# The bias line of an attention layer formed on 128 partitions and stored from all of them

## What was changed

The embedding reaches the chip with each head's column repeated 8 times (32x128, 16 KB instead of 2), so the product gives every line on 8 partitions. ScalarE copies all 128 partitions, and the store writes two copies from each partition instead of 16 from each of 16. What arrives in the scratch, its size and its place are the same, and so is the order of all steps.

```diff
+LINE_COPIES = HEADS // SKEW
...
-            emb = eb("emb", [BUCKETS, HEADS])
+            emb = eb("emb", [BUCKETS, P])
...
-            line = hT[0:HEADS, :, :].rearrange("p t f -> p (t f)")[:, 0:REL]
+            line = hT[:, :, :].rearrange("p t f -> p (t f)")[:, 0:REL]
...
-            sp.dma_start(d["line"], line.unsqueeze(1).broadcast_to([HEADS, P // SKEW, REL])).then_inc(line_stored, 16)
+            sp.dma_start(d["line"].rearrange("h (c n) r -> (h c) n r", n=LINE_COPIES), line.unsqueeze(1).broadcast_to([P, LINE_COPIES, REL]))\
+              .then_inc(line_stored, 16)
...
-                    pe.matmul(bank[0:HEADS, 0:REL], emb[:, :], onehot, start=True, stop=True)\
+                    pe.matmul(bank[:, 0:REL], emb[:, :], onehot, start=True, stop=True)\
...
-                    act.activation(line, bank[0:HEADS, 0:REL], ACT.Copy).then_inc(read.sem, 1)
+                    act.activation(line, bank[:, 0:REL], ACT.Copy).then_inc(read.sem, 1)
...
-        "emb": lay(L1_attn_emb_weight),
+        "emb": np.repeat(lay(L1_attn_emb_weight), P // HEADS, axis=1),
```

## The computation

```python
def _L1_attn_ref(x, emb_weight, qkv_w, o_w):      # x: [16, 256, 128]
    qkv = (x @ qkv_w.T).reshape(B, S, 3, 16, 64)
    ...
    bias = emb_weight[_rel_buckets(S)]             # [32, 16] by [q, k] -> [q, k, 16]
    bias = bias.transpose(2, 0, 1)[None]           # one [256, 256] matrix for each head
    scores = jnp.einsum('bhqd,bhkd->bhqk', q, k) * scale + bias
    attn = jax.nn.softmax(scores, axis=-1)
    a = jnp.einsum('bhqk,bhkd->bhqd', attn, v)
    return a.transpose(0, 2, 1, 3).reshape(B, S, 1024) @ o_w.T

x = layernorm(x + _L0_attn_ref(x, ...))            # windows of 64 keys and 16 memory keys
x = layernorm(x + _L0_ffn_ref(x, ...))             # fp4 quantise and dequantise
x = layernorm(x + _L1_attn_ref(x, ...))
x = layernorm(x + _L1_ffn_ref(x, ...))             # 16 experts, 8 taken, and a shared one
```

## The kernel as it stood

| | |
|---|---|
| time before, median of 3 runs | 204.14 us (203.64 to 204.39) |
| profiled execution: span of its slowest core | 201.2 us (the eight: 199.5 to 201.2) |
| granted TensorE clock, both dies | 1.000 |
| PE, PEld, DVE, ACT, POOL busy | 94%, 79%, 82%, 72%, 40% |
| chain that ended last | PE 66%, DVE 13%, ACT 8%, DMA 4%, POOL 4% |
| DMA queue of SyncE | 11232 packets, 17.10 MB, 35.6% of 16 engines |

### Its profile

One profiled execution on the slowest core, in us unless ns is written; L12 is line 12 of the kernel. 1 busy time (PEld: TensorE's weight loads), 2 busy tenths in 40 slices (PEclk: granted clock), 3 DMA queues, 4 the chain that ended last, 5 costly groups with the idle time before them and its releaser, 6 DMA issues.

```text
span 201.2 us, 5251 instructions; the slowest of 8 cores (199.5 to 201.2 us)
## 1 busy us (share of the span) xinstructions
PE 189.1 (94%) x1840; PEld 159.7 (79%) x1840; DVE 164.2 (82%) x581; ACT 144.2 (72%) x401; POOL 80.7 (40%) x110
## 2 busy tenths in 40 slices
PE   7858999999999989899998999999999999999991
PEld 6747887899679987667685967877675999999990
DVE  1459999898999679989999889898892598769863
ACT  3366776856797505899769899969999477756752
POOL 3069313592252341620001200743313756958740
PEclk9999999999999999999999999999999999999999
DMA  5898000899914942004000000170405900391000
GB/s 109 176 226 184 2 5 3 95 153 270 203 23 110 192 136 105 0 0 119 3 2 0 3 0 0 28 249 3 156 7 123 297 0 0 54 325 48 3 28 26
DMA packets 11258, 17.43 MB, mean 87 GB/s; under 512 B 1632, under 2 KB 8416, under 8 KB 11232
## 3 DMA queue, kind: packets, MB, share of 16 engines
q1 hardware_dynamic: 11232, 17.10, 35.6%
HBM read 16.27 MB, written 0.82 MB: 85 GB/s over the span
## 4 chain that ended last, share of the span: by engine, by line
PE 66%; DVE 13%; ACT 8%; DMA 4%; POOL 4%; issue 2%; SPq 1%; DVEq 0%; ACTq 0%; POOLq 0%
PE shared L742 6%; PE shared L608 5%; ACT e L1011 5%; PE outs L727 4%; PE shared L610 4%; PE shared L609 4%; PE scores L799 4%; DMA ident_x<-in_ident_x 4%; PE turned L709 4%; PE turned L815 3%; PE outs L834 3%; DVE e L1155 3%; PE scores L685 2%; PE shared L767 2%; DVE e L1167 2%; PE turned L897 2%
## 5 line engine op out<-in xcount | busy, mean ns | idle before, releaser
L1011 ACT ACTIVATE e<-e,neg_max 128x256 f32<-128x256 f32 x64 | 31.6, 505 | 0.0
L974 ACT ACTIVATE pT<-turned 128x512 f32<-128x512 f32 (+1 forms) x48 | 25.9, 592 | 3.5 <-PE turned L815 3.2
L1386 POOL TENSOR_TENSOR h_lo<-pT,h_hi 128x256 fp32r<-128x256 f32 x31 | 22.4, 740 | 7.9 <-ACT h_hi L1056 7.7
L1155 DVE CUSTOM_DVE_ANT_0 e<-scores,bias 128x256 f32<-128x256 f32 x64 | 23.3, 419 | 2.4 <-PE scores L799 2.3
L608 PE MATMUL shared<-xT_hi,w_hi 128*128 128x256 f32 x64 | 20.0, 312 | 2.2 <-ACT kT L957 1.7
L1167 DVE TENSOR_SCALAR e<-e,inv_sum 128x256 f32<-128x256 f32 x64 | 19.9, 353 | 1.1
L799 PE MATMUL scores<-kT,qT 64*128 64x256 f32 x128 | 18.1, 401 | 0.9 <-DVE neg_max L1155 0.9
L1361 POOL TENSOR_TENSOR experts_lo<-raw,experts_hi 128x384 fp32r<-128x384 f32 x9 | 8.8, 1010 | 24.4 <-ACT experts_hi L943 24.4
L609 PE MATMUL shared<-xT_lo,w_hi 128*128 128x256 f32 x64 | 18.0, 282 | 0.0
L610 PE MATMUL shared<-xT_hi,w_lo 128*128 128x256 f32 x64 | 18.0, 281 | 0.0
L1356 POOL TENSOR_TENSOR e<-e,inv_sum 128x320 f32<-128x320 f32 x16 | 11.1, 722 | 16.2 <-DVE inv_sum L1144 16.2
(11 more groups left out here) (219 smaller groups left out, 567.8 us busy)
## 6 DMA issues: line engine op xcount, KB each, us to landing
bias<-line_scratch SPq DMA_DIRECT2D x16, 192.0 KB, 6.2
raw<-in_w_qkv SPq DMA_DIRECT2D x10, 256.0 KB, 7.4
v<-comb_scratch SPq DMA_DIRECT2D x4, 512.0 KB, 6.8
qT<-comb_scratch SPq DMA_DIRECT2D x4, 512.0 KB, 10.1
raw<-in_experts SPq DMA_DIRECT2D x3, 576.0 KB, 3.7
raw<-in_experts SPq DMA_DIRECT2D x2, 768.0 KB, 4.3
w_out<-in_w_out SPq DMA_DIRECT2D x2, 512.0 KB, 4.7
raw<-in_w_qkv SPq DMA_DIRECT2D x4, 128.0 KB, 4.8
```

What stands on the lines that cost most here:

```text
L974: act.activation(pT[0:rows, b, part], turned[0:rows, part], ACT.Copy).then_inc(ready.sem, 1)
L1011: ins = act.activation(part, part, ACT.Exp, bias=neg_max[:, b, c:c + 1], scale=-1.0, accum_out=prob_sum[:, b, c:c + 1])
L1155: dve.tensor_tensor_reduce(e[:, b, c * SEQ:(c + 1) * SEQ], scores[:, par, qt * SEQ:(qt + 1) * SEQ], bias[:, half * HALF + 2 * pair + par, ...
L1386: pool.tensor_tensor(h_lo[:, g % RING, :], h[:, g % 3 * SEQ:(g % 3 + 1) * SEQ], h_hi[:, g % RING, :].bitcast(F32), ALU.subtract).then_inc( ...
```

## Expected

The prediction took TensorE to bound the kernel where the change acts. It added 0.1 us on TensorE and 0 from the transfers to 204.14 us, giving 204.2 us, range 203.5 to 204.8.

## On the chip

The kernel now needs 1.4% more time.

The changed kernel took 206.3 us (median; 205.52 to 207.83), the kernel before 203.89 us beside it. The ratio is 1.0142, with a 95% interval of 1.0073 to 1.0211: slower by 2.4 us between the medians (1.5 to 4.3 us by the interval), outside the range of the prediction.

The account below looks back on a forecast made before the run.

Parts of the forecast that it names:

- The terms for the engines: Line's product and copy: wider weight load adds at most 0.1 us on TensorE's path; ScalarE's 0.59 us copy should not move.
- It may land well before its 10.1 us, say in 5 to 7: Store of the lines, read from 128 partitions instead of 16: may land in 5 to 7 us instead of 10.1.
- 0 from the transfers: Store, weight and bias loads: an earlier store gains nothing, falling into slack of 3.6 and 19.7 us before first readers.
- strongest way to the faster side: A transfer now delays something the trace doesn't show, worth 1.1 us at most: 203.1 us; chance of faster 0.07.
- the 1.1 us of SyncE's wait: SyncE's queue waits for the store from about 43.2 to 44.3 us; bias loads could start that much sooner at best.
- The mechanism offered for the slower side: Store over 128 partitions takes 23 us, not 10; layer 1's first weights about 1.3 us late: 205.5 us; chance of slower 0.07.
- the 11.9 us of slack: First chunk of layer 1's weights: landed by 45.3 us, its reader at 57.2 us.

## Looking back

### Why the prediction was wrong

**The main cause.** The store of the lines and the six weight loads behind it, let loose together, crowd each other down to 37 to 111 GB/s for 6 us (slowest core). During that TensorE breaks off in a dense run of 64 small matmuls and idles for 0.6 to 1.6 us on seven of eight cores, without a semaphore to wait for; on the slowest core of the profiled run its clock then falls to half for some microseconds. With the six weight loads held back until the store had landed, and everything else as changed, the kernel took 203.55 us beside 203.51 us of the kernel before (ratio 1.0011, interval 0.9985 to 1.0036), against a ratio of 1.0142 with them let loose. With the weight loads and the bias loads sent out right behind a store of one copy (32 KB in place of 511) the run was whole on all cores too, so it takes both.

**The terms for the engines were right.** The prediction gave the product 0.1 us more and the copy nothing. The product went from 0.95 to 1.05 us on the path, the copy of 511 columns from 0.586 to 0.597 us.

**"It may land well before its 10.1 us, say in 5 to 7", said of the store, was wrong in the kernel and right for the store alone.** The queue's wait for the store ended 10.2 us after the issue on the slowest core of both kernels. With nothing behind it the store landed in 6.5 us. The data left SBUF faster, at up to 380 GB/s instead of 98, and the time was lost again behind it.

**The step that failed is "0 from the transfers".** It compared when the data lands with when its first reader starts. That comparison held: the first weight conversion and the first bias reader waited for no transfer. What failed is the conclusion that transfers with slack up to their reader cost nothing. From the start of the run of 64 to the next projection the changed kernel needed 0.8 to 3.8 us more than the kernel before, on all eight cores (seven with a break in the run), and TensorE waited for no transfer there. How the crowd reaches TensorE there is not shown.

**One way in which transfers stop TensorE is shown, but it isn't the break.** An engine also needs its instructions, and they come by the same DMA engines: the trace shows packets of 16,384 bytes on a queue of their own. Where bias loads all read the same copy of the line, TensorE stood on all eight cores after the 697th matmul of its program, for 2.1 to 8.7 us, and went on 1.3 to 1.4 us after such a block had come. With the program shifted by 22 matmuls it stood after the 579th, which is the same recorded instruction (the 1,211th) as the 577th in the unshifted program. In the changed kernel the block for that place came at 43.2 to 47.1 us, before the change at 40.0 to 43.9 us, but still in time. And with the store from partitions 0 to 15 it came at 42.6 to 46.5 us, with the run of 64 whole and no time lost. The prediction's strongest way to the faster side even spoke of a transfer that delays something unseen, and took the 1.1 us of SyncE's wait as its bound.

**The slow store protected the kernel.** The prediction took the change for harmless, because the bytes, pieces and order stay. What changed is the pace: 98 GB/s from partitions 0 to 15, 196 GB/s from partitions 0, 8, ..., 120, and from all 128 up to 380 in one half microsecond, 209 on average when the store was alone. With the heads on partitions 0 to 15 and the store reading those alone, product and copy still 128 wide, the ratio was 0.9991 (0.9967 to 1.0016). With the heads on every eighth partition and 16 copies from each it was 1.0139. At 98 GB/s the second weight load held SyncE's queue for over 4 us, which spread the weight loads; in the changed kernel that hold was 0.83 us, and on the slowest core all six were queued by 37 us. The Trainium skill, "SBUF — State Buffer", section on the DMA port swizzle, derives the port of a partition from bits 4 to 2 and bit 6 of its number, 16 ports in all. By that rule partitions 0 to 15 reach 4 ports, every eighth partition 8, all 128 reach 16. The measured 98 and 196 GB/s agree with 4 and 8 ports; that all 128 partitions give four times the first shows in one half microsecond alone (380), not in the average of 209.

**The range.** The mechanism offered for the slower side, a store at under half its rate that makes the weights late for their reader, isn't what happened. The store was too fast, not too slow. Its sum was off as well: 23 us instead of 10 are 13 us, which leaves 1.1 us behind the 11.9 us of slack and not 1.3.

**The clock's share.** On the slowest core TensorE was busy for 0.44 of the 2 us from 40 us on, and its granted clock was 0.76 from 42 to 44 us and 0.50 (1.2 of 2.4 GHz) from 44 to 46. 32 matmuls took 5.44 us instead of 3.84, so 1.6 of that core's 3.8 us come with the lower clock, the rest with the break and what it moved. The other seven cores kept 1.00 from 32 to 50 us; the spans of six of them grew by 1.0 to 2.4 us, that of core 0 by 3.4 us, in several short breaks.

**What stays open.** The break in the run of 64 small matmuls is not at the end of a block of instructions: it comes after the 489th to 495th matmul of the program, while blocks, by the count of 256 records, end at about 456 and 577, and with the program shifted by 22 it came after the 518th to 525th, not at the same place. It keeps to its time instead: 7.1 to 7.5 us after the issue of the store, 7.1 to 7.8 us in the shifted program. That the run is vulnerable because its matmuls are small and dense is a guess: with the same crowd 8 us later the slowest core's TensorE was busy throughout with large ones, but another core took 39 matmuls, small ones among them, in 2 us at 55 GB/s and did not break off. That it needs the store and the weight loads together, and that no shown semaphore ends it, is measured. What exactly is held up is not. It begins before the break: TensorE's semaphore event for the 32nd matmul of the run comes 1.05 to 2.50 us after that matmul's recorded start on all eight cores, where it is 0.25 us before the change, and ScalarE, which waits for it, starts 0.8 to 2.3 us late. With the weight loads held back, with the store of one copy, with the store from partitions 0 to 15 and with the crowd 8 us later that event was on time on all cores (within 0.1 us). Nor is it shown where in the way to HBM the 5 to 6 us at 37 to 111 GB/s are lost. All eight cores do the same at once; a run with one core's traffic alone wasn't made. Nor was anything tried on whether the recording of the trace has a part in the hold-up.

### What to carry to other kernels

Before a transfer is made faster, look at what is queued behind it: a slow transfer may be what spaces the others out. Slack up to the first reader of the data isn't the only slack, since instructions come over the same DMA engines. Try to hold the second transfer until the first has landed: here that gave back all of the loss. Moving the crowd away from the dense run of small matmuls kept the run whole and still left a ratio of 1.0074. A wait marked "issue" that repeats after the same instruction on all cores, with an instruction packet inside it, is a late block of instructions.

### What the runs showed of the hardware

- The pace of a store from SBUF to HBM goes with the places of its source partitions more than with their number: 98 GB/s from 0 to 15, 196 GB/s from 0, 8, ..., 120, both with 16 partitions and 256 pieces of 2,044 bytes. From all 128 it was 380 GB/s in its best half microsecond and 209 on average.
- A store of 511 KB by each of eight cores at once landed in 6.5 us alone, and its wait ended after 10.2 us (8.4 to 11.9 by core) when 1.5 MB of loads stood right behind it; those loads then moved 37 to 111 GB/s for 6 us and took 11.5 us to land instead of 4.5.
- Under the store and the loads together TensorE's semaphore event for a matmul came 1.05 to 2.50 us after the matmul's recorded start, on all eight cores, instead of 0.25 us, so an engine that waits for it starts late although the record shows the work as begun long before.
- TensorE takes its program in blocks of 16,384 bytes, and the places where it stood for one lie 256 recorded instructions apart (the 1,211th, 1,467th and 1,723rd, which are the matmuls 577, 697 and 821).
- Eight loads of 192 KB that read one copy of the lines, unshifted, landed in 18.5 us (median), against 7.0 us for the same bytes from 16 copies. They were issued behind weight loads still under way, so not all of the difference is the one copy; from 50 to 64.9 us the queue was 96.6% busy and moved 0.91 MB, which is 61 GB/s.
